# Attention with another order of steps, and half of a stack's transfers issued from ScalarE

## The diff under test

The list of steps gets other places: the projections of q, k and v, one matmul group per unit, skip the units that hold a "pv" step, and the maxima, the top rows, the cuts and the adapter steps move by some units. Half of the transfers that fill a stack (6 of 12) are issued by ScalarE, the transfer of the top rows by SyncE. The "low" cut is made by VectorE in one instruction in place of two on GpSimd.

```diff
+QK_PLACES = (
+    ((((-5, 1), (-5, 2), (-5, 4), (-5, 5)), (-5, 6)), (((-5, 7), (-5, 8), (-5, 9), (-5, 10)), (-4, 0))),
...
+    ((((1, 2), (1, 4), (1, 5), (1, 7)), (1, 8)), (((1, 8), (1, 9), (2, 0), (2, 1)), (2, 2))),
+)
...
-    for c, (q, k, split) in enumerate((((-5, 1), (-5, 5), -4), ((-3, 1), (-3, 5), -2), ((-2, 5), (-1, 1), 0), ((1, 1), (1, 5), 2))):
...
-        for i, kind in enumerate(("hi", "rest", "mid", "low")):
-            put(split, 4 + i, 8, kind, c)
-        put(2 * c - 3, 1, 7, "ascore", c)
-        put(2 * c - 3, 2, 7, "asub", c)
-        put(2 * c - 3, 4, 7, "aexp", c)
-        put(2 * c - 3, 6, 7, "anorm", c)
+        put(2 * c - 4, 9, 8, "hi", c)
+        put(2 * c - 4, 10, 8, "rest", c)
+        put(2 * c - 3, 0, 8, "mid", c)
+        put(2 * c - 3, 1, 8, "low", c)
+        put(2 * c - 3, 4, 7, "ascore", c)
+        put(2 * c - 3, 5, 7, "asub", c)
+        put(2 * c - 3, 6, 7, "aexp", c)
+        put(2 * c - 3, 8, 7, "anorm", c)
         put(2 * c - 2, 1, 7, "amix", c)
-        put(2 * c - 1, 9, 7, "aout", c)
+        put(2 * c - 1, 1, 7, "aout", c)
...
-        put(g - 3, 0, 0, "stack", g)
+        put(g - 3, 0 if g % 2 else 2, 0, "stack", g)
         for u in range(NU):
-            put(g - 2, u, 3, "max", g, u)
+            put(g - 2, u + 2, 3, "max", g, u)
             put(g, u, 2, "prob", g, u)
-        put(g - 2, NU - 1, 8, "neg", g)
-        put(g - 1, 3, 5, "mrow", g)
+        put(g - 1, 1, 8, "neg", g)
+        put(g - 1, 7, 5, "mrow", g)
+        put(g - 1, 8, 9, "toprow", g)
...
+        def fill_stack(eng, pair, slot, half):
+
+            for r in range(NS):
+                of_q, of_k = PART_Q[r], 3 + PART_K[r]
+                to = r * HD + half * HALF
+                own = half * 64 + pair * 32
+                eng.dma_start(stacks[to:to + HALF, slot, :, :, :],
+                              parts[own:own + 32, :, :, :].rearrange("p w i t -> p (w i) t")[:, of_q:of_k + 1:of_k - of_q, :]
+                              ).then_inc(s_stack[slot], 16)
...
-                    sp.wait_ge(s_parts, 2 * (b * NK + c + 1))
+                    sp.wait_ge(s_parts, b * NK + c + 1)
                     sp.sem_inc(s_sp_passed, 1)
                     wait(sp, s_pmm, (b * G + g - SLOTS + 1) * NU)
...
+                    fill_stack(sp, pair, slot, 0)
+                if kind == "toprow":
+                    g, = a
+                    sp.wait_ge(*short_read(b, "mrow", g))
+                    sp.dma_start(q_stack[KROWS:KROWS + 3, g % SLOTS, :, :], top_rows[:, g % 2, :]).then_inc(s_toprow_in[g % 2], 16)
...
+                if kind == "stack":
+                    g, = a
+                    act.wait_ge(s_parts, b * NK + g // 2 + 1)
+                    wait(act, s_pmm, (b * G + g - SLOTS + 1) * NU)
+                    fill_stack(act, g % 2, g % SLOTS, 1)
...
-                    act.wait_ge(*short_read(*step))
-                    act.dma_start(q_stack[KROWS:KROWS + 3, g % SLOTS, :, :], top_rows[:, g % 2, :]).then_inc(s_toprow_in[g % 2], 16)
...
-                if kind == "low":
-                    c, = a
-                    pool.wait_ge(s_mid, b * NK + c + 1)
-                    for which in range(2):
-                        pool.tensor_tensor(parts[:, which, 2, :], turned[:, which, :], parts[:, which, 1, :], ALU.subtract).then_inc(s_parts, 1)
...
+                if kind == "low":
+                    c, = a
+                    dve.wait_ge(s_mid, b * NK + c + 1)
+                    dve.tensor_tensor(parts[:, :, 2, :], turned[:, :, :], parts[:, :, 1, :], ALU.subtract).then_inc(s_parts, 1)
```

More of the change, by code:

```diff
@@ L547 @@
 PER_STACK = NS * 2 * 16
+QK_PLACES = (
[4 rows of a table added]
+)
+V_PLACES = (
+    (((-2, 0), (-2, 1), (-2, 2), (-2, 4)), (-1, 6)), (((-1, 9), (-1, 10), (0, 0), (0, 1)), (0, 2)),
+    (((0, 2), (0, 4), (0, 5), (0, 7)), (0, 8)), (((0, 8), (0, 9), (1, 0), (1, 1)), (1, 2)),
+)
+PROJ_PLACES = (
+    (((10, 2), (10, 4), (10, 5), (10, 7)), (9, 0), (10, 8)), (((10, 8), (10, 9), (10, 10), (11, 0)), (9, 0), (11, 1)),
+    (((12, 0), (12, 1), (12, 2), (12, 4)), (11, 0), (12, 5)), (((12, 5), (12, 7), (12, 8), (12, 9)), (11, 5), (12, 10)),
+)
 def batch_schedule():
@@ L560, in put, with spread @@
         plan.append((slot * NU + unit, rank, step))
-    def spread(slot, unit, *step):
-        for k in range(NK):
-            put(slot, unit + k, 6, *step, k)
+    def spread(places, *step):
+        for k, (slot, unit) in enumerate(places):
+            put(slot, unit, 6, *step, k)
     put(-8, 0, 9, "load")
@@ L571, in batch_schedule @@
         put(-7, 5 + t, 8, "normal", t)
-    for k, u in enumerate((2, 4, 7, 9)):
+    for k, u in enumerate((3, 6, 8, 10)):
         put(-6, u, 7, "xt", k)
         put(-6, u, 8, "xlo", k)
-    for c, (q, k, split) in enumerate((((-5, 1), (-5, 5), -4), ((-3, 1), (-3, 5), -2), ((-2, 5), (-1, 1), 0), ((1, 1), (1, 5), 2))):
[L577 to L580, removed]
-        for i, kind in enumerate(("hi", "rest", "mid", "low")):
-            put(split, 4 + i, 8, kind, c)
-        put(2 * c - 3, 1, 7, "ascore", c)
-        put(2 * c - 3, 2, 7, "asub", c)
-        put(2 * c - 3, 4, 7, "aexp", c)
-        put(2 * c - 3, 6, 7, "anorm", c)
-        put(2 * c - 2, 1, 7, "amix", c)
-        put(2 * c - 1, 9, 7, "aout", c)
@@ L589, in batch_schedule @@
[L589 to L592, removed]
+    for c, of_c in enumerate(QK_PLACES):
+        for which, (places, turn) in enumerate(of_c):
+            spread(places, "qk", c, which)
+            put(*turn, 7, "turn", c, which)
+            put(*turn, 8, "sum", c, which)
+        put(2 * c - 4, 9, 8, "hi", c)
[6 more added lines that the diff above has]
+        put(2 * c - 3, 8, 7, "anorm", c)
+        put(2 * c - 2, 1, 7, "amix", c)
+        put(2 * c - 1, 1, 7, "aout", c)
@@ L593, in batch_schedule @@
+    for t, (places, copied) in enumerate(V_PLACES):
+        spread(places, "v", t)
+        put(*copied, 7, "vcopy", t)
     for g in range(G):
-        put(g - 3, 0, 0, "stack", g)
+        put(g - 3, 0 if g % 2 else 2, 0, "stack", g)
         for u in range(NU):
-            put(g - 2, u, 3, "max", g, u)
+            put(g - 2, u + 2, 3, "max", g, u)
             put(g, u, 2, "prob", g, u)
-        put(g - 2, NU - 1, 8, "neg", g)
-        put(g - 1, 3, 5, "mrow", g)
+        put(g - 1, 1, 8, "neg", g)
+        put(g - 1, 7, 5, "mrow", g)
+        put(g - 1, 8, 9, "toprow", g)
@@ L603, in batch_schedule @@
         put(g + 1, 6, 5, "onorm", g)
-    for k, (slot, unit) in enumerate(((5, 7), (6, 8), (7, 7), (8, 8))):
+    for k, (slot, unit) in enumerate(((5, 10), (6, 9), (7, 10), (8, 9))):
         put(slot, unit, 7, "yt", k)
         put(slot, unit, 8, "ylo", k)
[L607 to L610, removed]
+    for t, (places, loaded, out) in enumerate(PROJ_PLACES):
+        put(*loaded, 9, "resload", t)
+        spread(places, "proj", t)
+        put(*out, 7, "out", t)
     return plan
@@ L865, in _ @@
                         pe.wait_ge(s_ak, 4)
-                    pe.wait_ge(s_parts, 2 * (b * NK + c + 1))
+                    pe.wait_ge(s_parts, b * NK + c + 1)
                     for t in range(NT):
@@ L1176, in _ @@
                     dve.wait_ge(s_qk, n + 1)
-                    wait(dve, s_parts, n - 1)
+                    wait(dve, s_parts, b * NK + c)
                     bank = long_bank(b, "qk", c, which)
```

## The program it belongs to

```python
x = x + 0.5 * ffn(layernorm(x))
x = x + attn(layernorm(x))
x = x + 0.5 * ffn(layernorm(x))

def attn(x):                      # w_attn, w_proj, adapter_wte
    q, k, v = split_heads(x @ w_attn.T)
    q, k = rope(q), rope(k)
    p = softmax(causal(q @ k.T / sqrt(16)))
    y = p @ v
    a = gating * softmax(q @ ak.T / sqrt(512))   # ak, av from the 10 adapter rows
    return merge_heads(y + a @ av) @ w_proj.T

def ffn(x):                       # ternary weights, int8 steps
    h = silu(x / 128 @ w_gate.T) * (x / 128 @ w_up.T)
    h = trunc(clip(128 * h))
    return trunc(clip(128 * (h @ w_down.T)))
```

## Where the time went without the edit

| | before |
|---|---|
| median of 3 runs | 1390.47 us (1381.84 to 1391.33) |
| profiled execution | 1387.99 us |
| its span | 1386.3 us |
| TensorE busy | 1258.3 us (91%) |
| VectorE busy | 819.3 us (59%) |
| ScalarE busy | 558.4 us (40%) |
| GpSimd busy | 338.0 us (24%) |
| TensorE busy, 590 to 870 us | 66.13 + 64.58 + 61.82 + 65.84 = 258.4 of 280 us |
| stack transfers | 384, 64.0 KB each, from SyncE's queue |

### One profiled run, no edit

The page is one execution under the profiler, slowest core; times in us unless marked ns, Lnnn a source line. Parts: engine busy times, 40 slices in busy tenths (PEclk is TensorE's granted clock), DMA queues, the critical chain, the costliest instruction groups (busy, mean ns, idle before and its releaser), DMA issues. The chain is left out here.

```text
span 1386.3 us, 20379 instructions
## 1 busy us (share of the span) xinstructions
PE 1258.3 (91%) x7292; PEld 891.7 (64%) x7292; DVE 819.3 (59%) x1464; ACT 558.4 (40%) x958; POOL 338.0 (24%) x480
## 2 busy tenths in 40 slices
PE   5999999999757998899988999888968999999998
PEld 4878788887644554555555555554446778887886
DVE  4765656555655865566665766676514756555544
ACT  3533333333212554455545444445525433333332
POOL 3610000001532343333443334334216500000000
PEclk9999999999878998999999999999998999999999
DMA  5402020121335322243433433254225220010101
GB/s 175 141 30 69 1 92 0 38 99 46 97 43 65 59 44 39 40 90 61 78 44 64 69 78 55 39 82 72 57 80 168 89 91 1 25 66 0 61 1 46
DMA packets 75161, 86.40 MB, mean 62 GB/s; under 512 B 9008, under 2 KB 50560, under 8 KB 75072
## 3 DMA queue, kind: packets, MB, share of 16 engines
q1 hardware_dynamic: 74304, 84.32, 26.6%
q10 hardware_dynamic: 768, 0.92, 0.3%
HBM read 47.07 MB, written 12.58 MB: 43 GB/s over the span
## 5 line engine op out<-in xcount | busy, mean ns | idle before, releaser
L1194 DVE TENSOR_REDUCE at_top<-at_ps 128x1 f32<-128x384 f32 (+3 forms) x352 | 220.2, 637 | 140.0 <-PE at_ps L906 138.7
L325 PE MATMUL f_ps<-all_xT,all_w_gu 128*128 128x512 f32 (+1 forms) x704 | 280.4, 398 | 12.9 <-POOL all_w_gu L442 11.5
L327 PE MATMUL f_ps<-all_xT,all_w_gu 128*128 128x512 f32 (+1 forms) x704 | 279.1, 396 | 0.0
L326 PE MATMUL f_ps<-all_xT,all_w_gu 128*128 128x512 f32 (+1 forms) x704 | 278.6, 396 | 0.0
L1033 ACT ACTIVATE at_probs<-at_ps 128x512 f32<-128x512 f32 (+1 forms) x352 | 191.6, 556 | 173.9 <-PE at_ps L927 167.8
L904 PE MATMUL at_ps<-at_stacks 96*128 96x384 bf16 (+3 forms) x512 | 143.2, 312 | 30.9 <-DVE at_top L1194 22.6
L343 PE MATMUL f_ps<-f_w_dn,f_inter 128*128 128x512 f32 (+1 forms) x704 | 168.1, 394 | 0.0
L325 PEld LDWEIGHTS f_ps<-all_xT,all_w_gu 128*128 128x128 f32 (+1 forms) x704 | 131.8, 187 | 46.0 <-POOL all_w_gu L442 11.9
L927 PE MATMUL at_ps<-at_stacks 99*128 99x256 bf16 (+3 forms) x512 | 132.4, 311 | 24.3 <-ACT at_probs L1033 24.1
L481 DVE SCALAR_TENSOR_TENSOR f_prod<-f_sign,f_prod 128x512 f32<-128x512 bf16 (+1 forms) x120 | 98.9, 824 | 92.5 <-ACT f_sign L383 64.8
L326 PEld LDWEIGHTS f_ps<-all_xT,all_w_gu 128*128 128x128 f32 (+1 forms) x704 | 132.2, 188 | 33.1
(11 more groups left out here) (132 smaller groups left out, 1742.9 us busy)
## 6 DMA issues: line engine op xcount, KB each, us to landing
at_stacks<-all_parts SPq DMA_DIRECT2D x384, 64.0 KB
h<-all_res SPq DMA_DIRECT2D x32, 256.0 KB, 2.1
all_xa<-h SPq DMA_DIRECT2D x8, 1024.0 KB, 6.3
all_res<-h SPq DMA_DIRECT2D x32, 256.0 KB, 3.4
all_staging<-in_w_gateT SPq DMA_DIRECT2D x20, 256.0 KB, 3.0
all_staging<-in_w_upT SPq DMA_DIRECT2D x20, 256.0 KB, 3.5
all_staging<-in_w_downT SPq DMA_DIRECT2D x20, 256.0 KB, 3.4
all_res<-in_x SPq DMA_DIRECT2D x16, 256.0 KB, 3.4
```

Source lines behind the costliest of these rows:

```text
L325: pe.matmul(out, w_gu[:, HI, which, k, cols], xT[:, HI, k, :], start=(k == 0), stop=False)
L326: pe.matmul(out, w_gu[:, HI, which, k, cols], xT[:, LO, k, :], start=False, stop=False)
L327: mm = pe.matmul(out, w_gu[:, LO, which, k, cols], xT[:, HI, k, :], start=False, stop=(k == NK - 1))
L1194: dve.tensor_reduce(top[:, g % 2, t, h0:h0 + nh], ps[:, bank, 0:nh * m].rearrange("p (h k) -> p h k", h=nh), AX, ALU.max).then_inc(s_max, 1)
```

## Timing with the edit

The edit cost 5.5% of the run time.

The changed kernel takes 1464.14 us (median; 1463.6 to 1466.44), the kernel before 1390.78 us in the same measurement: ratio 1.0547, 95% interval 1.0518 to 1.0575. It is slower by 73 us; the profiled span grew from 1386.3 to 1462.5 us.

The account below looks back on a forecast made before the run. It took TensorE's in-order stream, coupled tightly to ScalarE's exponentials, to bound the kernel where the change acts. Its terms, 54 - 24 - 3 - 8 = +19 us, turned 1390 into about 1409 us, range 1358 to 1438.

Parts of the forecast that it names:

- Direction and mechanism: Attention: six issues between two exponentials hold ScalarE 4.4 us and TensorE loses time; sum +19 us, slower.
- the rule that a hold costs TensorE its length less 2.7 us: ScalarE's holds in attention: six issues, 4.4 us, cost TensorE 1.7 us each time, 32 times: 54 us.
- The one case: ScalarE held from 599.67 to 602.91, 3.24 us of wait and cast; TensorE said to lose 0.52 us by it.
- the 24: ScalarE's casts of the high parts waiting for stacks: 13 holds of 4.6 us, 1.9 us each, give back about 24 us.
- The gains of 35 us: Forecast savings in attention: 24 us from casts' waits, 3 from top row issues, 8 from steadier filler work.
- 3 from the top rows: Moving 32 top row issues, 0.73 us each, off ScalarE gives perhaps 3 us more.
- 8 from steadier filler work: TensorE's weight loads waiting 34.5 us for VectorE's maxima: steadier filler work gives back perhaps 8 us.

Follow-up runs that it names:

- the split alone: The kernel before, with six of the 12 transfers of a stack issued by ScalarE and nothing else changed: 1423.14 us, ratio 1.0252.

## Looking back

### Why the prediction was wrong

The main cause of the outcome: ScalarE issues half of the transfers of each stack in its own instruction stream; each time this holds it for about 4.35 us, 32 times, during which it makes no exponentials; TensorE, which may be only two units ahead, runs out of free banks. With all transfers put back on SyncE and everything else of the change kept, the kernel took 1388.49 us, against 1464.14: this is 75.7 us, all of the measured loss. With ScalarE kept busy by small activations in place of its issues, it took 1443.9 us at a hold of 3.72 us. And nearly all of the loss comes from the place of half of these holds: with those of the even stacks moved from unit 2 to unit 4 of their slot, same length and number and the same transfers in ScalarE's queue, the kernel took 1395.51 us. So it is ScalarE's time at that place, and not the second queue. The new order of steps has a part in it: the split alone, on the kernel before, cost 33 us, the new order without the split nothing, and both together 73 us.

Point by point, the prediction against the runs:

- Direction and mechanism (six issues hold ScalarE 4.4 us, TensorE stops): right. It forecast 1409 us and a range to 1438, too little.
- The step that failed: the rule that a hold costs TensorE its length less 2.7 us, so 1.7 us, and 54 us for all 32. Measured, a hold cost 2.4 us on average in the new order (75.7 us / 32, with all that hangs on it), and 1.05 us in the old one (33.6 us / 32). The rule was read from one wait of one cast in the old order and carried over to all places of the new one. There the pauses beside holds of odd stacks (unit 0) were 1.7 us on average, those of even stacks (unit 2) 4.0 us, from 2.6 to 5.5. At unit 2 ScalarE starts its issues 0.3 to 1.3 us late, since it waits for the low cut that VectorE has just begun. In the one followed closely TensorE had there only short "pv" groups (0.63 and 0.41 us) between its scores. And once in each sequence a "pv" step could not start, as ScalarE's copy of v stood behind the issues (20.8 us in 4 waits). The diff showed the stack right behind the low cut, and no projection in unit 3.
- The one case was misread, too. The prediction took 0.52 us as TensorE's loss; that is the idle time before a weight load, which runs beside the matmuls. The matmuls around it stood still for 0.09 us (603.25 to 603.34):

```profile
602.86 0.39 PE L808 MATMUL at_ps<-all_w_qkv,all_xT 128*128 128x512 f32 x1
...
603.34 0.34 PE L927 MATMUL at_ps<-at_stacks 99*128 99x384 bf16 x1
```

  Read rightly, this place had room for a hold of over 3 us, which would have made the forecast lower still. For the old order the sum came out near, 54 - 24 = 30 us forecast and 33 us measured with the split alone, and that is in part luck: the casts' wait for stacks, the source of the 24, fell there only from 45.6 to 31.4 us.
- A term was missing, the clock. Behind the long pauses TensorE worked at a lower granted clock (0.65 in one stretch of 3 us, with a matmul of 0.63 in place of 0.40 us). TensorE's busy time is 30.5 us longer with the issues on ScalarE than with them on SyncE, for the same matmuls. On the kernel before, where the same split left pauses of 1.9 us on average, it grew by only 6.3 us. Pauses longer by 51 us thus came with a span longer by 79 us. The sum of the pauses does not give this term by itself: with the even stacks at unit 4 it was only 4 us above the kernel with all 12 on SyncE, and the busy time 13.5 us.
- The gains of 35 us (24 from the casts, 3 from the top rows, 8 from steadier filler work): the order, the top row and the cut together gave nothing (1388.49 against 1389.58 us in one measurement). It is the new order and not the split that took most of the casts' wait, 45.6 to 15.0 us with all transfers on SyncE, and TensorE's own wait for exponentials went from 24.1 to 2.4 us. But new waits of TensorE stood in their place: 22.1 us of transposes for a subtraction of VectorE that the new order puts one unit too late, 13.3 us of projections for their bank, and 8.4 us of scores for the transfer of the top rows. With the subtraction a unit earlier the kernel took 1377.33 us. What the top row's move and the cut's move are worth each alone was not run.
- Against this, the holds at good places were priced too high. With even stacks at unit 4, 32 holds cost at most some 7 us over none (1395.51 against 1388.49, in two measurements), though TensorE still pauses 1.7 us beside the odd ones: TensorE then hardly waits for the maxima (gaps before those scores 3.4 us in place of 14.0, counting pauses of over 0.1 us in attention). A pause can take the place of another one.

SyncE had no need of help. In the kernel before its 12 issues took 8.89 us and it was mainly the casts that waited for them, 45.6 us; in the new order, with all 12 on SyncE, they waited 15.0 us. The Trainium skill, "DMA: Bandwidth & Descriptors", section "Issuing engines are not separate DMA queues", says that issuing from several engines only saves the time that a sequencer takes to initiate the transfers. The traces agree: SyncE's part fell from 8.89 us in one stack of the kernel before to 4.36 to 4.57 us, and the half that it was spared stood in ScalarE's stream, where TensorE waited for it. The Trainium skill, "Perfetto Trace Analysis", section "DMA Optimizations", says that balancing transfers across the engines that can issue them may help if generating their descriptors is the bottleneck. That condition was not met here: with all 12 on SyncE again the kernel lost nothing.

### What to carry to other kernels

Issuing a transfer is work of the engine that issues it, about 0.72 us each here, in order with its arithmetic; before moving issues to a compute engine, look who waits for that engine and for how long the waiter can go on without it, at the very place where the issues will stand. Slack belongs to a place in the schedule, not to the kernel: the same 4.3 us came with 4.0 us of pause at one unit, and two units later TensorE waited for ScalarE 1.7 us in all beside 14 such holds. Price a pause of TensorE with the clock behind it, and when a gain doesn't arrive, look for the wait that has replaced the old one.

### What the runs showed of the hardware that was not expected

Six issues of 64 KB took ScalarE about as long (4.32 to 4.58 us in the changed kernel) as SyncE (4.36 to 4.57 us), although both issued at the same time, and SyncE alone needed 8.7 us for 12 in most stacks: neither slowed the other by more than some 0.2 us there. In the kernel before with the split some of ScalarE's holds took up to 5.5 us; why was not looked into. The granted clock fell behind single pauses: after one of 5.44 us it was 0.50 (1.2 GHz) over a whole stretch of 3 us in which TensorE was busy all the time (636 to 639 us of the changed kernel), and 1.00 again from 642 us on. With the split alone on the kernel before, the matmul behind a pause of 1.05 us took 0.39 us, as at full clock.
